# Two attention and expert layers in one launch: gate from raw residuals, normalisation on ScalarE, split masks, smaller routing groups, one block per layer

### What does this kernel compute?

```python
# x, ctx: (32, 128, 128) f32;  16 heads of 8;  8 experts, 2 per token
x = x + attention_0(layernorm(x), ctx, ctx)        # softmax(q k^T * scale) v, then Wo
x = x + experts_0(layernorm(x))                    # F = 408
x = x + attention_1(layernorm(x), ctx, ctx)
x = x + experts_1(layernorm(x))                    # F = 256

# experts: probs = softmax(xn @ gate.T + gate_b); the 2 largest, renormalised, weigh
#   layer 0: silu((xn @ gp.T + gp_b) * (xn @ up.T + up_b)) @ down.T + down_b
#   layer 1: (silu(xn @ w1.T) * (xn @ w3.T)) @ w2.T
```

### Which lines change?

- The logits are made from the raw residuals: TensorE transposes `X`, not `XN2`; the gate's columns are centred once, so that the mean drops out, and the logits are multiplied by 1/deviation for a whole group (`scaled`), in layer 0 with the bias added after it. Logits come a step earlier (lag 6, not 7).
- ScalarE normalises the rows, ahead of attention and after it, with one activation a batch, from `lean` = -mean/deviation. GpSimd and VectorE no longer do it, and the reciprocal deviations after attention are made for a group at once.
- `split_heads` writes its masks in pieces (two quads, then one, then one, in three steps).
- Nine routing groups, seven of four batches and two of two, with two sets of buffers; before, six of eight or four.
- `dw` is loaded in two DMAs, partitions 0 to 95 and the rest; half of the pad rows are issued by ScalarE's queue.
- Attention, experts and combine of a layer are one block: the barriers between them become semaphore waits. The combine's exponential is taken before the experts.

```diff
-PICKS = (range(0, 8), range(8, 16), range(16, 20), range(20, 24), range(24, 28), range(28, 32))
-PICK = 8
+PICK = 4
+PICKS = tuple(range(PICK * k, PICK * k + PICK) for k in range(7)) + (range(28, 30), range(30, 32))
...
-                                sp.dma_start(dw[:], t[f"{tag}_downT"]).then_inc(params_read, 16)
+                        for part in (slice(0, 96), slice(96, KD)):
+                            sp.dma_start(dw[part], t[f"{tag}_downT"][part]).then_inc(params_read, 16)
 
                         sp.wait_ge(table, 1)
-                        for e in range(EXPERTS):
+                for e in range(0, EXPERTS, 2):
                             at = sp.value_load(pad_at[0:1, e:e + 1], min_val=0, max_val=EXPERTS * REGION - P)
                             sp.dma_start(sorted_rows[layer][bass.ds(at, P), :], pad_rows[P * e:P * e + P, :]).then_inc(pads_in, 16)
-                        sp.wait_ge(pads_in, 16 * EXPERTS)
...
-                        def split_heads(c):
+                def split_heads(c, quads):
+                    if quads.start == 0:
                             pool.wait_ge(kh_ready, c + 1)
...
-                            nc.gpsimd.tensor_tensor(KHD[:, c % 2, :, :], KH[:, c % 2, :].bitcast(F32).unsqueeze(1).to_broadcast([P, QUADS, NT]),
-                                                    head_mask[:].unsqueeze(2).to_broadcast([P, QUADS, NT]), ALU.mult).then_inc(khd_ready, 1)
+                    size = quads.stop - quads.start
+                    nc.gpsimd.tensor_tensor(KHD[:, c % 2, quads, :], KH[:, c % 2, :].bitcast(F32).unsqueeze(1).to_broadcast([P, size, NT]),
+                                            head_mask[:, quads].unsqueeze(2).to_broadcast([P, size, NT]), ALU.mult).then_inc(khd_ready, size)
...
-                            if c < NCH and r == 0:
-                                normalize(c)
-                                split_heads(c)
...
+                    if c < NCH and r > 0:
+                        split_heads(c, slice(0, 2) if r == 1 else slice(r, r + 1))
...
                         def transpose_tokens_after(k):
-                            pe.wait_ge(xn2_ready, k + 1)
-                            nc.tensor.transpose(bank_o[:, 2 * P:3 * P], XN2[:, k, 0:D], ident[:]).then_inc(xt2_done, 1)
+                    nc.tensor.transpose(bank_o[:, 2 * P:3 * P], X[:, k, :], ident[:]).then_inc(xt2_done, 1)
...
+                        nc.tensor.matmul(bank_o[:, P:P + EXPERTS], ones[:], gate[:], start=True, stop=True).then_inc(b_done, 1)
...
-                            if is_batch(n - 7):
-                                transpose_tokens_after(n - 7)
+                    if is_batch(n - 6):
+                        if not tail:
+                            pe.wait_ge(x_done, n - 5)
+                        transpose_tokens_after(n - 6)
...
+                def normalize(c, k):
+                    b = CHUNK * c + k
+                    act.wait_ge(lean_ready, [b in range(part.start, part.stop) for part in NORM].index(True))
+                    need(act, xt_done, c)
+                    nc.scalar.activation(XN[:, k, :], X[:, b, :], ACT.Identity, bias=lean[:, b:b + 1],
+                                         scale=rstd[:, b:b + 1]).then_inc(xn_ready, 1)
+
+                def normalize_after(b):
+                    act.wait_ge(lean2_ready, [b in batches for batches in PICKS].index(True) + 1)
...
+                    nc.scalar.activation(XN2[:, b, 0:D], X[:, b, :], ACT.Identity, bias=lean2[:, b:b + 1],
+                                         scale=moments[:, b, 1:2]).then_inc(xn2_ready, 1)
...
+                act.wait_ge(table, 1)
+                for e in range(1, EXPERTS, 2):
+                    at = act.value_load(pad_at[0:1, e:e + 1], min_val=0, max_val=EXPERTS * REGION - P)
+                    act.dma_start(sorted_rows[layer][bass.ds(at, P), :], pad_rows[P * e:P * e + P, :]).then_inc(pads_in, 16)
+                act.wait_ge(shifted, 2)
+                nc.scalar.activation(PR[:], SHIFTED[:], ACT.Exp).then_inc(exp_out, 1)
...
+                    def scaled(self):
+                        dve.wait_ge(rstd2, self.g + 1)
+                        dve.wait_ge(x_done, x_count(PICKS[self.g][-1] + 6))
+                        V.tensor_tensor(LG[:, self.part, :], LG[:, self.part, :], self.across(moments[:, self.part, 1]),
+                                        ALU.mult).then_inc(self.picking, 1)
...
+            def on_sync(sp):
+                sp.wait_ge(tables_ready, 1)
+                sp.wait_ge(scattered, 16 * 2 * B)
+                sp.wait_ge(pads_in, 16 * EXPERTS)
                         for n in range(S):
...
                         pe.wait_ge(params_read, 16 * N_PARAMS)
-                        pe.wait_ge(low_ready, 2)
+                pe.wait_ge(low_ready, 4)
+                pe.wait_ge(tables_ready, 1)
...
+            def on_sync(sp):
+                for i in range(4):
+                    sp.wait_ge(y_out[i], 16 * SUBTILES // 4)
                         rows = results[layer][0:TRASH].rearrange("(b p c) d -> p b c d", c=2, p=P)
...
+                with nc.Block() as block:
+                    @block.sync
+                    def _(sp):
+                        for stage in stages:
+                            stage[0](sp)
```

More of the change, by code:

```diff
@@ L1 @@
+import math
 from contextlib import ExitStack
@@ L1093, in experts, with isb, sem, dram @@
-        def experts(layer, w_high, w_low, dw, bias, params_read, low_ready):
+            def isb(name, shape, dtype=F32):
+                return inner.enter_context(nc.sbuf_tensor(f"{name}_{tag}", shape, dtype))
+            def sem(name):
+                return inner.enter_context(nc.semaphore(f"{name}_{tag}"))
+            def dram(name, shape):
+                return nc.dram_tensor(f"{name}_{tag}", shape, F32, kind="Internal").ap()
+            NT = CHUNK * P
+            stats = isb("stats", [P, B, 6])
@@ new lines, in attention @@
+            over = flat_e[:, 0:EXPERTS * B].rearrange("p (e b) -> p e b", e=EXPERTS)
+            past = flat_e[:, EXPERTS * B:EXPERTS * (B + SUBTILES)].rearrange("p (n e) -> p n e", e=EXPERTS)
+            jumps = flat_e[:, EXPERTS * (B + SUBTILES):EXPERTS * (B + 2 * SUBTILES)].rearrange("p (n e) -> p n e", e=EXPERTS)
+            at = EXPERTS * (B + 2 * SUBTILES)
+            starts, begins = flat_e[:, at:at + SUBTILES], flat_e[:, at + SUBTILES:at + 2 * SUBTILES]
+            CC = [isb(f"CC{i}", [P, 2, PICK * EXPERTS]) for i in range(2)]
@@ new lines, in attention @@
+            MASK = [isb(f"MASK{i}", [P, PICK * EXPERTS]) for i in range(2)]
+            RUN = [isb(f"RUN{i}", [P, PICK * EXPERTS]) for i in range(2)]
+            POS = [isb(f"POS{i}", [P, PICK * EXPERTS]) for i in range(2)]
+            PLACE = [isb(f"PLACE{i}", [P, 2, PICK * EXPERTS]) for i in range(2)]
+            SL = [isb(f"SL{i}", [P, 2, PICK]) for i in range(2)]
+            CH, CHI = ([isb(f"{name}{i}", [P, EXPERTS * PICK], BF16) for i in range(2)] for name in ("CH", "CHI"))
+            CARRY = isb("CARRY", [P, len(PICKS) + 1, EXPERTS])
@@ new lines, in attention @@
+            tiles_of, tiles_to, skip = isb("tiles_of", [P, EXPERTS]), isb("tiles_to", [P, EXPERTS]), isb("skip", [P, EXPERTS])
+            IDX = isb("IDX", [P, 2, B], I32)
+            pad_at = isb("pad_at", [P, EXPERTS], I32)
+            OS = isb("OS", [P, 2, 3, P])
+            RD = isb("RD", [P, 2, HEADS])
+            ON = isb("ON", [P, 2, D])
+            ONT = isb("ONT", [D, 2, P])
+            C = isb("C", [P, 2, CHUNK, D]) if layer == 0 else None
+            k_rows = [dram(f"k_rows{c}", [HEADS, ROWS, NT]) for c in range(NCH)]
@@ new lines, in attention, with first @@
+            q_rows = [dram(f"q_rows{c}", [HEADS, ROWS, NT]) for c in range(NCH)]
+            bank_s, bank_st, bank_o = banks[0:2], banks[2:4], banks[4]
+            bank_c, bank_ot, bank_x = banks[5], banks[6], banks[7]
+            def first(bank):
+                return lambda c: bank if c == 0 else bank_c
+            bank_ct, bank_k, bank_xt, bank_q, bank_v = (first(b) for b in (bank_c, bank_st[0], bank_st[1], bank_x, bank_ot))
+            k_params, q_params, v_params, o_params = sem("k_params"), sem("q_params"), sem("v_params"), sem("o_params")
@@ new lines, in attention, with group_at @@
+            table, high_ready, shifted = sem("table"), sem("high_ready"), sem("shifted")
+            SHIFTED, PR, Z = shifts
+            NORM = (slice(0, CHUNK), slice(CHUNK, 2 * CHUNK), slice(2 * CHUNK, 5 * CHUNK), slice(5 * CHUNK, B))
+            STEPS = range(B + 11)
+            FIRST = 2 if layer == 0 else 1
+            PICK_OPS = FIRST + 16
+            def group_at(n, lag):
+                for g, batches in enumerate(PICKS):
+                    if n == batches[-1] + lag:
+                        return g
+                return None
@@ new lines, in pieces_at, with x_count, made_at @@
+            def pieces_at(n):
+                c, r = n // CHUNK + 1, n % CHUNK
```

(186 more changed lines are left out.)

1900 lines of the change are left out of this document (857 added, 1043 removed).

### What does the profiler show before the change?

The page is one execution under the profiler, slowest core; times in us unless marked ns, Lnnn a source line. Parts: engine busy times, 40 slices in busy tenths (PEclk is TensorE's granted clock), DMA queues, the critical chain, the costliest instruction groups (busy, mean ns, idle before and its releaser), DMA issues. The chain is left out here.

```text
span 1088.4 us, 21276 instructions
## 1 busy us (share of the span) xinstructions
PE 811.2 (75%) x5770; PEld 581.2 (53%) x5770; DVE 616.8 (57%) x1769; ACT 465.5 (43%) x1203; POOL 474.0 (44%) x587
## 2 busy tenths in 40 slices
PE   5788889888700699999922688799879840999970
PEld 2344545445400599999921245455545520888860
DVE  6565475567360477777738655565476543444435
ACT  2343444445310366666633234443344430555544
POOL 5524343556770133333313323523554774355540
PEclk8687685789555799999975566875688755999995
DMA  6584353434420122121134434442443222222217
GB/s 196 157 193 129 99 158 109 123 101 120 175 82 31 39 55 54 53 55 52 46 104 126 145 84 128 106 116 89 122 124 104 65 78 56 68 77 79 76 53 232
DMA packets 95079, 110.41 MB, mean 101 GB/s; under 512 B 13393, under 2 KB 70033, under 8 KB 94609
## 3 DMA queue, kind: packets, MB, share of 16 engines
q1 hardware_dynamic: 84408, 85.65, 28.9%
q0 software_dynamic: 9984, 23.41, 6.6%
q10 hardware_dynamic: 576, 0.00, 0.0%
HBM read 61.64 MB, written 47.88 MB: 101 GB/s over the span
## 5 line engine op out<-in xcount | busy, mean ns | idle before, releaser
L809 DVE TENSOR_REDUCE MX_L<-bank 128x4 f32<-128x512 f32 x256 | 170.2, 683 | 125.1 <-PE bank L509 123.1
L1161 POOL DMA_INDIRECT results<-Y_F,index x144 | 138.2, 960 | 193.2 <-ACT Y_F L1239 113.7
L705 ACT ACTIVATE E_L<-bank 128x512 f32<-128x512 f32 x256 | 139.0, 595 | 139.0 <-PE bank L523 133.3
L410 POOL DMA_INDIRECT sorted_rows<-XN,IDX_L x128 | 130.3, 1018 | 34.9 <-issue 34.7
L1206 PE MATMUL bank<-dw_L,HT_F 102*128 (+2 forms) x864 | 120.3, 275 | 2.6 <-ACT HT_F L1244 2.6
L523 PE MATMUL bank<-QD,KC 97*128 97x512 f32 x256 | 120.0, 559 | 0.9 <-issue 0.9
L1263 DVE TENSOR_TENSOR XL_F<-bank,XH_F 128x128 fp32r<-128x128 f32 x144 | 41.2, 286 | 125.0 <-ACT XH_F L1228 117.5
L1206 PEld LDWEIGHTS bank<-dw_L,HT_F 102*128 102x128 f32 (+2 forms) x864 | 107.8, 191 | 6.5 <-issue 3.5
L530 PE MATMUL bank<-E_L,VA_L 128*32 128x128 f32 x2048 | 108.1, 344 | 0.0
L1191 PE MATMUL bank<-w_high_L,XH_F 128*128 x288 | 105.6, 367 | 2.9 <-issue 1.4
L1228 ACT ACTIVATE XH_F<-bank 128x128 fp32r<-128x128 f32 x144 | 39.9, 277 | 151.8 <-PE bank L1197 148.6
(11 more groups left out here) (163 smaller groups left out, 1561.4 us busy)
## 6 DMA issues: line engine op xcount, KB each, us to landing
k_rows_L<-BIG SPq DMA_DIRECT2D x48, 256.0 KB
KC<-k_rows_L SPq DMA_DIRECT2D x16, 768.0 KB, 5.7
q_rows_L<-BIG SPq DMA_DIRECT2D x48, 256.0 KB
QD<-q_rows_L SPq DMA_DIRECT2D x128, 96.0 KB
XG_F<-sorted_rows SPq DMA_DIRECT2D x144, 65.0 KB
R_C<-results SPq DMA_DIRECT2D x8, 1024.0 KB, 9.7
bias<-in_L_biasB SPq DMA_DIRECT2D x1, 3264.0 KB
results<-Y_F,index POOLq DMA_INDIRECT x144, 2.2
```

The costliest lines, as they stand in the source:

```text
L410: pool.indirect_dma_start(sorted_rows[layer], bass.IndirectOffsetOnAxis(IDX[:, choice, b:b + 1], 0), XN2[:, b, :], None).then_inc(scattere ...
L705: nc.scalar.activation(E[:, g, :, :], by_head(bank_st[g % 2][:]), ACT.Exp, scale=scale).then_inc(exp_done, 1)
L809: V.tensor_reduce(MX[:, n % 2, QUADS * g:QUADS * g + QUADS], by_head(bank_s[g % 2][:]), AX_X, ALU.max, negate=True).then_inc(max_done, 1)
L1161: pool.indirect_dma_start(results[layer], bass.IndirectOffsetOnAxis(index[:, n:n + 1], 0), Y[:, n % 4, :], None).then_inc(y_out[n % 4], 16)
```

### How fast was the old version?

| what | value |
|---|---|
| time, median of 3 | 1100.84 us (1094.18 to 1105.43) |
| profiled execution | 1090.12 us, its span 1088.4 us |
| PE busy, granted clock | 811.2 us (75%), 0.765 of full speed on average |
| DVE / ACT / POOL busy | 616.8 / 465.5 / 474.0 us |
| PE busy in 60 to 290 us (attention, layer 0) | 199.0 of 230 us, clock 0.76 |
| PE busy in 320 to 360 us | 0 of 40 us |
| PE busy in 370 to 610 us | 194.5 of 240 us, clock 0.90 |
| PE busy in 700 to 930 us (attention, layer 1, and its end) | 165.4 of 230 us, clock 0.67 |

### What was predicted before the run?

The prediction saw time lost at stage ends where nothing computes and in the attention loop, where TensorE works with short waits. Savings of 37 + 11 + 10 + 45 + 25 = 128 us gave 973 us, 920 to 1030 in 8 of 10 cases.

### What happened to the run time?

| what | before | after |
|---|---|---|
| time, median (lowest to highest) | 1101.8 us (1089.23 to 1115.25), 10 runs | 988.97 us (970.49 to 1004.26), 10 runs |
| profiled execution, its span | 1090.12, 1088.4 us | 986.09, 984.3 us |
| granted clock of TensorE, mean of the span | 0.765 | 0.819 |

The kernel became faster by 113 us in the medians. The predicted 973 us was 16 us too low, and the time lies inside the range of 920 to 1030.

A forecast was written before the change was run, and what follows sets the result against it.

The forecast's parts named there:

- The load of dw: Start of layer 0's experts: 1.69 MB at 23 GB/s on too few DMA engines; cut in two, it lands before the scatters.
- The ends of attention: Attention to experts: layer 0 starts near 322 us, gaining about 37; layer 1 gains 11 from shared pads and two-batch last groups.
- The combines: Last scatter to load of its rows at each combine, 8.6 us: a direct wait saves 10 us for both layers.
- The wait for the normalised rows: Attention loop: TensorE waited 21.1 us in 230 us of layer 0; transposing X itself saves about 45 us, both layers.
- Masks in pieces: Attention: VectorE operations lengthen beside GpSimd's 3.6 us mask; pieces, and a steadier clock where gaps close, save 25 us.
- the two terms of the loop, 45 and 25: Attention loops: 45 us from TensorE's wait for normalised rows, 25 us from mask pieces and a steadier clock.
- The rival, 1130 us: Load still slow in two parts, ScalarE's exponentials held: loop loses 50 us, ends give back 21; slower had chance 0.03.

### Why the time came out at 989 us

**The main cause.** TensorE no longer waits in every attention step for rows that VectorE normalises. That wait (55.7 us in the kernel before) is gone, and the two attention loops ran at a higher granted clock (0.79 and 0.84; before, 0.76 and 0.69). With the raw rows alone added to the kernel before (the gate left uncentred and the logits unscaled), the time fell from 1106.5 to 1042.3 us; added to a kernel whose dw was already loaded in two parts, it fell from 1075.8 to 1015.9. So this part is worth some 60 us of the 113 in the medians; between the lowest times of the same kernels it is 81 in both cases, so its size is known to some 20 us only. The mean clocks of the runs rose with it: 0.726 to 0.757 in the kernel before, 0.763 to 0.807 with the raw rows; where dw was in two parts, 0.749 to 0.771 without them and 0.770 to 0.815 with them. The load of dw in two parts is worth 31 (1106.5 to 1075.8 when done alone), and the missing barriers 21 to 25 (putting them back took 989.0 to 1009.9). Against them stand 11 us that the change lost at the starts of the two attentions together. In the medians these make about 103; the other 10 us of the measured 113 were not isolated, and could be any of the smaller parts or the spread between runs.

**The load of dw: right.** The prediction read 23 GB/s for 1.69 MB and concluded that 103 partitions run on too few DMA engines, so that 96 and 7 would land before the scatters. In a stretch of the kernel before in which nothing else ran, the load moved 27 GB/s at a DMA share of 0.06, that of one engine in 16. With the load cut in two and nothing else changed, dw's issue to the experts' first transpose shrank from 74.9 to 50.8 us.

**The ends of attention: the size failed.** The prediction had the experts of layer 0 start near 322 us, 35 after dw's issue, for 37 us of gain, and had 11 more in layer 1 from pads on two queues and routing groups of two at the end. The traces gave 29.5 and 5.5. The step that failed is the belief that shorter last groups end the scatters sooner. GpSimd issues them one after another, most 1.27 us apart, and 25 or 26 of layer 0's 64 remain when dw is issued, with the old groups and with the new. The last one is issued 39 us after dw's issue before the change and 40 after it; in layer 1 38 and 38. Beyond the load of dw, what was gained there is the barrier's time: putting the barriers back cost 6.6 and 4.7 us at these two places.

**The combines: right, a little small.** 10 us were forecast for the waits in place of barriers; 8.6 us became 2.3 in each layer, 12.7 in all.

**The wait for the normalised rows: the right wait, but it paid in another way.** The prediction put it at 45 us for both layers, as idle time of TensorE that goes; taken away alone it was worth some 60. With raw rows and dw in two parts, the loops' idle time fell by 19 us only, since TensorE then waited longer for the maxima (40.0 us, not 22.8), and busy time fell by 30, for nearly the same matmuls at a higher clock. So the idle time saved was less than half of the term, and the clock, which the prediction put into another term, made up for that.

**Masks in pieces: failed.** The prediction gave 25 us to shorter VectorE operations beside smaller masks and to a steadier clock. With the masks whole again in the changed kernel the time was 993.2 us, ratio 0.8882 to the kernel before, where the changed kernel has 0.891. The smaller masks did not shorten VectorE's work: two groups of operations took 7 us more beside the whole masks, the multiply that scales the logits took 7 us more beside the pieces, and VectorE was busy 609.1 us with whole masks and 612.0 with pieces. The `PLACE` operation at 1.14 us, on which the prediction went, was a mean of 2.05 us in a form that only groups of eight batches have and 0.22 in the other; in the changed kernel with whole masks none took over 0.42. A higher clock came with the raw rows, without any pieces. So it was luck that the two terms of the loop, 45 and 25, came close to the 71.5 us by which the traces show both loops shorter, from the first transposed scores to dw's load: over nearly the same stretches TensorE's idle time fell by 18 us, not 45, and its busy time by 49.

**What the prediction missed: the gate on the path of the start.** The centring makes TensorE wait in its first step for the gate, whose loads stand behind eight pieces of `wo`: 16.0 us of waits, and the first transposed scores 6.2 us later in layer 0 and 5.3 in layer 1. With the gate's loads issued earlier in the changed kernel they came 6.0 and 4.9 us sooner, and it took 976.7 us.

**The rival, 1130 us: did not come about.** The prediction named this slower end for the case that the load stayed slow in two parts and ScalarE held its exponentials behind the new row normalisations, so that the loops lost 50 us. ScalarE's busy time in the two loops rose from 224 to 257 us, with its row normalisations in it, and the loops went from 526 to 459 us.

**What stays open.** Layer 1's experts took 3.8 us longer (137.0 against 133.2), at a clock of 0.96, not 0.98, over that stretch; why was not tried. The groups of four and ScalarE's normalisation were not run by themselves, and neither was the pads' second queue. Why the clock rises with the raw rows is open too: the idle time of a loop does not tell it (35 us with a clock of 0.84 in layer 1 of the changed kernel, 17 us with 0.67 in layer 0 with the raw rows alone).

### What carries over to other kernels?

A short wait that recurs in every step of a matmul loop can cost more than the idle time that goes with it: here 19 us of idle time went, and the kernel gained some 60. Sum the waits per releaser, start with the one that recurs, and price it by several runs and by busy time against clock, since the next wait grows and the clock changes. When a transfer sets the start of a stage, read its GB/s and the DMA share in a stretch where nothing else runs; a share of one engine in 16, as here with 103 partitions, is a reason to cut its first dimension. When an operand moves to the first step of a loop, look where its load stands in the queue.

### What did the runs show of the hardware?

- The clock changes how long the same matmuls take. In the eight loops of the changed kernel, the kernel before, raw rows alone, and raw rows with dw in two parts, TensorE's busy time was 197 to 235 us and the clock 0.67 to 0.84, while their product stayed at 158 to 166 us. The idle time of a loop does not tell its clock: layer 1 of the changed kernel had 35 us of it and a clock of 0.84, layer 0 with raw rows alone 17 us and 0.67. In a stretch with no matmul (332 to 356 us of the kernel before) the records show 0.50, the lower of the two levels (1.2 GHz); so a mean of 0.69 over a loop is a mix of both. The Trainium skill ("TensorE: Matmul & The Clock Gate", "Part 1: The HAM clock gate") calls the low level the default state that activity lifts, which agrees with that stretch.
- The spread between runs of one kernel goes with the clock: the changed kernel took 970.5 us at a mean of 0.840 and 1004.3 at 0.797. One trace can thus mis-size a part by 20 us (the one with raw rows alone took 1061.8 us, the median of its runs 1042.3); medians of several runs, and idle time apart from busy time, are safer.
- A copy of 128x8 on VectorE ended only with GpSimd's mask beside it. The timeline of the kernel after:

```profile
56.72 1.89 POOL L427 TENSOR_TENSOR BIG<-BIG,head_mask 128x1024 fp32r<-128x1024 f32 x1 [7.49 <-issue]
...
57.29 1.35 DVE L1094 COPY CARRY_L<-first_slot 128x8 f32<-128x8 f32 x1
```

  Both end at 58.6 us. With the 3.6 us mask the same copy took 3.06. The Trainium skill ("SBUF — State Buffer", "SBUF: two separate sides") has one of the two engines hold the port pair that they share for a whole instruction while the other stands. The trace agrees: the mask began first, and the copy ended with it. In the time of this kernel it does not show: with whole masks it took 993.2 us, with pieces 989.0.
